# Query-half stores issued from ScalarE, and another order of scans, normalisations and a shared maximum in the opening stages

## The edit

The wait and the store of each group's query halves leave SyncE's list. ScalarE issues them behind its second eviction of the next group; the last group's store comes behind the key evictions. On ScalarE the bounding of value group 1 moves behind the second eviction of group 0, that of value group 2 behind the third; the fourth eviction of group 0 moves ahead of `normalise(group(3))`, and `normalise(group(4))` ahead of the second eviction of group 2. TensorE calls `share_maxima` for its second use one product earlier in group 3; VectorE calls the matching `spread_maxima` ahead of `layernorm(group(5))` and `copy_maxima` right behind it.

```diff
--- before.py
+++ after.py
@@ -423,11 +423,6 @@
                 sp.dma_start_transpose(hT_rows[k].rearrange("p h s a n -> p (h s a) n"),
                                        hhl[k].rearrange("p h s d -> p (h s d)")).then_inc(h_turned[k], 16)
 
-            def store_queries(k):
-                sp.wait_ge(q_hi, DB * (k + 1))
-                sp.wait_ge(q_lo, DB * (k + 1))
-                sp.dma_start(q_scr[k * GT:(k + 1) * GT].rearrange("s p m -> p s m"),
-                             qst[k % QUERY_HOMES].rearrange("p s h a n -> p s (h a n)")).then_inc(q_stored[k % QUERY_HOMES], 16)
             load_x_group(0)
             sp.dma_start(wm_s, wm.rearrange("(a p) d -> p a d", p=P)).then_inc(wvm_in, 16)
             load_x_group(1)
@@ -448,26 +443,21 @@
             load_x_group(4)
             load_value_scan(3)
             turn_rows(3)
-            store_queries(0)
             load_x_group(5)
             sp.wait_ge(h_turned[3], 16)
             load_keys(3)
             load_value_scan(4)
             load_keys(4)
-            store_queries(1)
             load_x_group(6)
             load_value_scan(5)
             load_keys(5)
-            store_queries(2)
             load_x_group(7)
             sp.wait_ge(q_product, 3 * DB)
             load_keys(7)
             load_value_scan(6)
-            store_queries(3)
             sp.wait_ge(q_product, 4 * DB)
             load_keys(6)
             load_value_scan(7)
-            store_queries(4)
 
 
             def load_values(g):
@@ -490,10 +480,8 @@
                 sp.wait_ge(adj_cast, HC * t + m + 1)
                 sp.dma_start(adj_scr[rows(t), m * SC:(m + 1) * SC], a_q[m % 2]).then_inc(adj_kept[m % 2], 16)
 
-            store_queries(NG - 3)
             sp.wait_ge(value_scanned, NG)
             load_values(0)
-            store_queries(NG - 2)
             sp.wait_ge(q_stored[0], query_stores(NG - 2))
             for t in range(2):
                 load_query(t)
@@ -502,7 +490,6 @@
             sp.wait_ge(keyT_made, 2 * GT)
             load_values(1)
             load_values(2)
-            store_queries(NG - 1)
             sp.wait_ge(r_made, NG)
             sp.wait_ge(hT_made, (NG - DMA_TURNED) * GT)
             sp.wait_ge(value_turned[TURNED_TO[0]], 16)
@@ -809,7 +796,7 @@
 
             SHARED_AT = {3: (2, 4, 5)}
             TURNED_AHEAD_OF = {3: 1}
-            SHARED_AHEAD_OF = {3: DB - 1}
+            SHARED_AHEAD_OF = {3: DB - 2}
 
             def query_products(k):
                 if k < DMA_TURNED:
@@ -1104,8 +1091,6 @@
                     act.activation(mhl[:, :, 0, :], m32, ACT.Copy, scale=col(G_M)).then_inc(weight_hi, 1)
             normalise(group(2))
             upper_rows(2)
-            bound_values(1)
-            bound_root(1)
 
 
             def upper_h(k):
@@ -1114,6 +1099,11 @@
                     act.activation(hT[k - DMA_TURNED][:, 0, :, s * P:(s + 1) * P], bank(s).rearrange("p (a n) -> p a n", a=DB),
                                    ACT.Relu).then_inc(h_hi, 1)
 
+            def store_queries(k):
+                act.wait_ge(q_hi, DB * (k + 1))
+                act.wait_ge(q_lo, DB * (k + 1))
+                act.dma_start(q_scr[k * GT:(k + 1) * GT].rearrange("s p m -> p s m"),
+                             qst[k % QUERY_HOMES].rearrange("p s h a n -> p s (h a n)")).then_inc(q_stored[k % QUERY_HOMES], 16)
             def query(k, o):
                 act.wait_ge(q_product, DB * k + o + 1)
                 if o >= 2 or k:
@@ -1123,19 +1113,25 @@
 
             query(0, 0)
             query(0, 1)
+            bound_values(1)
+            bound_root(1)
+            query(0, 2)
             bound_values(2)
             bound_root(2)
-            query(0, 2)
             root(group(3))
+            query(0, 3)
             normalise(group(3))
-            query(0, 3)
             upper_rows(3)
-            for o in range(DB):
-                query(1, o)
+            query(1, 0)
+            query(1, 1)
+            store_queries(0)
+            query(1, 2)
+            query(1, 3)
             root(group(4))
             query(2, 0)
+            normalise(group(4))
             query(2, 1)
-            normalise(group(4))
+            store_queries(1)
             query(2, 2)
             query(2, 3)
             bound_values(3)
@@ -1144,6 +1140,7 @@
                 upper_h(k + 1)
                 query(k, 0)
                 query(k, 1)
+                store_queries(k - 1)
                 if k + 2 < NG:
                     root(group(k + 2))
                     normalise(group(k + 2))
@@ -1180,10 +1177,12 @@
             act.wait_ge(q_stored[2], query_stores(5))
             upper_keys(range(GT))
             query(NG - 1, 1)
+            store_queries(NG - 2)
             split_upper(0)
             query(NG - 1, 2)
             query(NG - 1, 3)
             upper_keys(range(GT, 2 * GT))
+            store_queries(NG - 1)
             act.wait_ge(scales_made, 2)
 
 
@@ -1455,9 +1454,11 @@
             lower_rows(2)
 
             def query_step(k):
+                if k == 5:
+                    spread_maxima(4, 5, 2)
                 layernorm(group(k))
                 if k == 5:
-                    spread_maxima(4, 5, 2)
+                    copy_maxima(4, 5, 2)
                 if k > DMA_TURNED:
                     lower_h(group(k - 1))
                 norm_scales(group(k))
@@ -1467,7 +1468,6 @@
                     wch.mark(dve.tensor_tensor(b2_b[:], b2_b[:], bm_b, ALU.add))
                     dve.tensor_reduce(mx[:, 4:5], w232, AX_XY, ALU.max, apply_absolute_value=True).then_inc(maxima_made, 1)
                 if k == 5:
-                    copy_maxima(4, 5, 2)
                     powers_below(wch, 4, 5, G_W2)
                     dve.tensor_copy(fl[:, 7:8], fl[:, 4:5]).then_inc(w2_scaled, 1)
                 scans(k - 3)
```

## What the kernel has to compute

```python
h = jnp.maximum(_layernorm(x, axis=-1), 0.0)
x = x + _L0_gnn_ref(h, key, value, adj, Wq, bq, Wk, bk, Wv, bv, Wm, bm)
h = jnp.maximum(_layernorm(x, axis=-1), 0.0)
x = x + _L1_gnn_ref(h, adj, weight, bias)

# _L0_gnn_ref(query, key, value, adj_matrix, ...)
q = query @ Wq.T + bq
k = key @ Wk.T + bk
v = value @ Wv.T + bv
scores = jnp.einsum('nd,md->nm', q, k) / q.shape[0] ** 0.5
adj_scores = scores * adj_matrix
adj_scores = jnp.where(jnp.abs(adj_scores) < 1e-05, -1000000000.0, adj_scores)
prob = jax.nn.softmax(adj_scores, axis=-1)
x = jnp.einsum('nm,md->nd', prob, v)
return x @ Wm.T + bm

# _L1_gnn_ref(x, adj, weight, bias)
return jnp.matmul(adj, jnp.matmul(x, weight)) + bias
```

## Baseline

| what | before |
|---|---|
| time, median of 3 runs (lowest to highest) | 2053.86 us (2049.75 to 2054.34) |
| the profiled execution's own time | 2049.25 us |
| its span | 2047.5 us |
| TensorE busy in the span | 2031.0 us (99%) |
| VectorE, ScalarE, GpSimd busy in the span | 1536.7, 841.6, 174.8 us |
| TensorE busy from 40 to 210 us | 163.52 of 170 us |
| DMA busy share from 60 to 120 us, by stretches of 20 us | 1.02, 1.04, 1.05 |

### Profiler output for the unedited kernel

The page is one execution under the profiler, slowest core; times in us unless marked ns, Lnnn a source line. Parts: engine busy times, 40 slices in busy tenths (PEclk is TensorE's granted clock), DMA queues, the critical chain, the costliest instruction groups (busy, mean ns, idle before and its releaser), DMA issues.

```text
span 2047.5 us, 25725 instructions
## 1 busy us (share of the span) xinstructions
PE 2031.0 (99%) x9419; PEld 932.1 (46%) x9419; DVE 1536.7 (75%) x2239; ACT 841.6 (41%) x1038; POOL 174.8 (9%) x136
## 2 busy tenths in 40 slices
PE   8999999999999999999999999999999999999999
PEld 4455444444444444444444444444444444444444
DVE  5896678778777877787778877787775876666665
ACT  4775446545544555445544554455443410000000
POOL 0670000000000000000000000000000101111110
PEclk9999999999999999999999999999999999999999
DMA  8978656755566456645665466545656445555551
GB/s 253 324 270 221 192 128 162 180 168 138 157 165 180 138 146 166 190 133 138 169 185 145 136 169 169 164 138 157 166 154 195 116 101 124 127 137 133 135 124 41
DMA packets 561999, 329.38 MB, mean 161 GB/s; under 512 B 489376, under 2 KB 489632, under 8 KB 557856
## 3 DMA queue, kind: packets, MB, share of 16 engines
q1 hardware_dynamic: 561952, 328.79, 59.6%
HBM read 139.99 MB, written 67.11 MB: 101 GB/s over the span
## 4 chain that ended last, share of the span: by engine, by line
PE 91%; DVE 4%; DMA 3%; ACT 1%; POOL 1%; issue 0%; SPq 0%; ACTq 0%; POOLq 0%
PE ps L918 31%; PE ps L929 31%; PE ps L1004 19%; PE ps L982 4%; PE ps L909 3%; DMA work_region<-in_adj_dram 1%; DMA work_region<-work_region 1%; PE ps L766 1%; DMA key_region<-in_x_dram 1%; PE ps L759 1%; PE ps L841 1%; DVE stats L1362 0%; DVE work_region L1387 0%; POOL work_region L712 0%; ACT work_region L1066 0%
## 5 line engine op out<-in xcount | busy, mean ns | idle before, releaser
L929 PE MATMUL ps<-key_region,work_region 128*128 128x512 f16 x3072 | 670.6, 379 | 0.5 <-DMA work_region<-q_scr 0.3
L918 PE MATMUL ps<-value_region,work_region 128*128 128x512 f16 x3072 | 668.3, 379 | 0.6 <-DMA work_region<-work_region 0.6
L918 PEld LDWEIGHTS ps<-value_region,work_region 128*128 128x128 f16 x3072 | 300.6, 98 | 363.2 <-DMA work_region<-work_region 1.1
L929 PEld LDWEIGHTS ps<-key_region,work_region 128*128 128x128 f16 x3072 | 300.4, 98 | 363.1 <-DVE work_region L1582 0.7
L1582 DVE SCALAR_TENSOR_TENSOR work_region<-ps,r_s,work_region 128x512 f32<-128x512 f32 x256 | 190.2, 749 | 155.1 <-PE ps L929 146.0
L1200 ACT ACTIVATE work_region<-work_region 128x1024 f32<-128x1024 f32 x128 | 134.8, 1053 | 350.7 <-DVE work_region L1549 350.7
L1555 DVE TENSOR_TENSOR work_region<-work_region 128x1024 f16<-128x1024 f32 x128 | 156.1, 1220 | 79.6 <-ACT work_region L1218 79.6
L1004 PE MATMUL ps<-key_region,work_region 128*128 128x512 f16 x896 | 196.0, 379 | 0.0
L1757 DVE SCALAR_TENSOR_TENSOR work_region<-ps,sc,work_region 128x256 f32<-128x256 f32 (+3 forms) x112 | 84.1, 751 | 136.1 <-PE ps L1004 136.1
L1206 ACT ACTIVATE work_region<-work_region,nbias,sc 128x1024 f32<-128x1024 f32 x128 | 158.4, 1238 | 52.4 <-DVE nbias L1575 52.4
L1192 ACT CAST work_region<-work_region 128x1024 bf16<-128x1024 f32 x128 | 133.6, 1044 | 107.2 <-DVE work_region L1538 107.1
(11 more groups left out here) (172 smaller groups left out, 1456.2 us busy)
## 6 DMA issues: line engine op xcount, KB each, us to landing
work_region<-in_adj_dram SPq DMA_DIRECT2D x32, 2048.0 KB, 8.4
adj_scr<-work_region SPq DMA_DIRECT2D x128, 256.0 KB, 2.7
value_region<-in_L_gnn_key_dram SPq DMA_DIRECT2D x8, 1024.0 KB, 11.8
work_region<-q_scr SPq DMA_DIRECT2D x32, 256.0 KB, 8.0
work_region<-in_x_dram SPq DMA_DIRECT2D x32, 256.0 KB, 3.9
x_scr<-work_region SPq DMA_DIRECT2D x32, 256.0 KB, 2.5
h_scr<-work_region SPq DMA_DIRECT2D x32, 256.0 KB, 3.1
work_region<-x_scr SPq DMA_DIRECT2D x16, 512.0 KB, 3.6
```

Of the source, the lines that this page charges most:

```text
L918: last = pe.matmul(bank(6 + b), pT[m][:, lh * (SC // P) + k, :], VV[:, (SC // P) * m + k, rh, :], start=(m == 0 and k == 0 and i == 0), st ...
L929: last = pe.matmul(bank(n % 4), qT[s[1]][:, lh, a, :], KT[:, rh, a, n * D:(n + 1) * D], start=(i == 0), stop=(i == 3 * DB - 1))
```

## Timing with the edit

New time over old: 1.0021, so close to no change.

The changed kernel took 2056.24 us, the median of 20 runs, against 2053.34 us (20 runs) of the kernel before: 2.9 us more by the medians. The ratio is 1.0021, with a 95% interval of 1.0014 to 1.0027: 4.3 us slower by the ratio, with 2.9 to 5.5 us as its interval. A small loss, but a certain one.

What follows compares the result with a forecast made beforehand. TensorE was taken to bound the kernel, so only idle time could be won: 3.8 us from three waits, less 0.8 us for later waits on VectorE and loads, 3 us in all, 2053.86 to about 2051 us, range 2046.5 to 2055 us.

Steps and rivals of the forecast that it cites:

- the gain of 3.8 us from three removed waits: TensorE's idle times at 68, 82 and 94 us (1.12, 1.10, 1.55 us) are removed by new orders, together 3.8 us.
- TensorE bounds the kernel, so only idle time can be won or lost: TensorE busy 2031.0 of 2047.5 us; from 40 to 210 us at most 6.5 us of idle time can be won.
- x group 6 is loaded some 3 us earlier, so the gain stands: With group 1's store off SyncE's queue, x group 6's load starts some 3 us earlier; most of the gain should stand.
- The danger is that ScalarE is held 3 us by each issue of a store: Late evictions and normalisations make TensorE wait 1 to 2 us in five groups; end near 2058 us; thought unlikely.
- Its own price for this way: If ScalarE's store issues take 3 us: five groups at 1 to 2 us, 3.8 us lost, ending near 2058 us.

Runs made afterwards that it cites:

- the new orders alone: Changed kernel with all stores back in SyncE's list at their places of before; against the kernel before: ratio 0.9997 (0.9989 to 1.0006), median 0.5 us less.
- the changed kernel's second set of runs: The changed kernel run again, nothing altered, against the kernel before: ratio 1.0016 (1.0007 to 1.0025), median 3.5 us more.

## Review

### Why the prediction was wrong

The prediction was 2051 us, a gain of some 3 us, and the kernel came out slower, by 2.9 us by the medians. Three steps failed: the gain of 3.8 us from three removed waits did not come, x group 6 landed no earlier, and the last group's store was given no cost at all, where it cost about 1.9 us. The main cause is the store of the last query group. On ScalarE's own queue it is issued in the middle of the DMA transpose of value group 0, stretches it from 7.35 to 10.69 us, and makes TensorE's first value product wait 1.92 us where it had not waited. Equal clock means a linear fit of the times over each run's mean granted clock, with a standard error of 0.4 us for a difference. With that store alone moved, and nothing else changed, the kernel was 1.9 us slower at equal clock (ratio 1.0012, 1.0002 to 1.0023) and TensorE waited 1.83 us. With the changed kernel's last store put later on the same queue, behind ScalarE's eviction of the first value product, the wait was gone, and the kernel came within 1.0 us of before at equal clock (ratio 1.0001, 0.9991 to 1.0011), against 2.8 us for the changed kernel itself.

The steps, one by one:

- TensorE bounds the kernel, so only idle time can be won or lost: this held in the main, with the clock left out. Between the two traces TensorE's idle time grew by 1.2 us and its busy time by 3.7 us, of which 3.1 us lie ahead of the first query product, where the clock was at half. Another 1.0 us was added between the first query product and the first value product, at full clock, where no work was added either. A part of it is short waits that the trace counts as busy: the 16 matmuls that turn a group of x span 1.91 us when nothing holds them, and 2.68 us in groups whose turning waits for ScalarE.
- Three waits, 3.8 us in all, are taken away: this step failed. With the new orders alone the kernel took the time of before (ratio 0.9997, 0.9989 to 1.0006; 0.3 us less at equal clock, standard error 0.4 us). The wait of 1.12 us at 68 us became one of 1.04 us at 73 us, for another eviction by ScalarE. The wait of 1.10 us ahead of the turning of x group 4 went, but one of 1.10 us came ahead of that of group 5. The wait of 1.55 us for the copied maximum became one of 0.86 us for the spread maximum (0.65 us with the orders alone). The trace points to VectorE as the reason: it was busy 9.65 of 10 us from 80 to 90 and again from 90 to 100 us before the change. The spread was put ahead of a layer normalisation, but row sums ahead of both held it until 91.65 us after the change. A wait that went let TensorE arrive earlier at data that a full VectorE makes no sooner: x group 7 was turned 74.4 us after the first query product with the orders alone, 74.6 us before. The first value product then started 0.7 us earlier than before, and behind it TensorE waited 2.9 us for VectorE in place of 1.3 us.
- x group 6 is loaded some 3 us earlier, so the gain stands: this failed too. Its issue came earlier, its data did not. Counted from the first query product, its issue moved from 38.1 to 35.9 us, but the load then took 18.41 us where it had taken 15.68 us, and landed 0.6 us later. With the stores alone moved it was issued at 35.9 us too and landed 1.4 us later than before. The DMA engines were full there (share 1.05), so an earlier issue only made a longer load. The issue itself moved by 2.2 us and not by 3, because SyncE issues this load behind the landing of the DMA transpose that turns x group 3, and that transpose took 9.8 us for 6.8 us. It ran beside the store of group 0, which ScalarE had issued 4.6 us earlier. In the five traces with the early stores on ScalarE's queue it took 8.0 to 12.1 us, and 6.7 to 7.1 us in the three without.
- The danger is that ScalarE is held 3 us by each issue of a store: it was not. Each issue took 0.37 to 0.43 us on ScalarE, the waits for the halves none that showed. SyncE's issues of loads still took up to 7.5 us with the stores gone, so a long issue on SyncE is not a matter of stores. (Its own price for this way did not add up either: five groups at 1 to 2 us each, on top of 2053.86 us, give 2059 to 2064 us and not 2058 us.) The loss came by a way that wasn't named: what the moved stores overlap. The prediction followed the first stores only, and did not ask what stands beside the last one, which it thereby put at nothing.

The two traces show where the loss lies. From the first query product to the first value product there were 110.2 us before and 113.5 us after, 3.3 us more: 0.9 us by the turning of x group 7, 0.4 us more of waiting for the stored queries (0.74 for 0.34 us), 1.9 us behind the transpose. From there to the end the trace after is 1.2 us shorter, of which 0.5 us are two waits for VectorE, 0.72 and 0.60 us, that shrank to one of 0.79 us. That leaves 2.2 us between these two traces, where the runs have 2.8 us at equal clock with a standard error of 0.4 us. With the last store back on SyncE or put later, 1.2 and 1.0 us stay. By subtraction they belong to the other seven stores, since the orders alone cost nothing that showed; which of them costs how much was not tried.

The Trainium skill, page "DMA: Bandwidth & Descriptors", section "Queues, rings and completion order", says that SyncE and ScalarE each have a row of rings on the same 16 DMA engines, and that an engine takes turns between the rows that hold work, packet by packet. By that rule a store on ScalarE's row gets its share at once, while one on SyncE's row waits behind the transpose's descriptors. The traces agree: the transpose took 10.3 to 10.8 us in the four with the store beside it, 6.8 to 7.35 us in the four without.

### What to carry to other kernels

Moving a transfer to another engine's queue takes an order away: what stood behind a critical transfer now runs beside it. Before such a move, look for each moved transfer at which landing TensorE waits for next, and keep bulk stores out of the time in which such a transpose is in flight (here 7 us from issue to landing). Waits of the bounding engine can't simply be summed to a gain where the engine behind them is nearly full (here VectorE, 96% of the stretch): here the waits came back at the next things that it made.

### What the runs showed of the hardware that was not expected

A wait of TensorE can cost more than itself. In the trace of the changed kernel's second set of runs the clock fell behind the wait of 2.12 us for the transpose. The 12 matmuls after it took 4.39 us, where they took 2.77 us after the wait of 1.92 us in its first trace. First the timeline, then the windows (length, busy time, clock, DMA share, GB/s):

```profile
163.48 4.39 PE L896 MATMUL ps<-work_region 128*128 128x512 f16 x12 [2.12 <-DMA work_region<-work_region]
```

```profile
162.00:164.00 2.00, 0.52 (x3) 1.00 0.86 283
164.00:166.00 2.00, 2.00 (x8) 0.61 1.04 398
166.00:168.00 2.00, 2.00 (x8) 0.54 1.20 468
168.00:170.00 2.00, 2.00 (x15) 1.00 0.96 404
```

That is 1.6 us on top of the wait. After waits of 1.92, 2.04 and 1.83 us in three other traces the clock stayed at 1.00 (2.4 GHz), so it does not happen each time, and it was not tried how often. The Trainium skill, page "TensorE: Matmul & The Clock Gate", section "Part 1: The HAM clock gate", says that the lower clock is the default and that activity releases the higher one; this trace agrees, with the clock down behind an idle stretch and back at 1.00 by 168 us under steady matmuls.
